# Turning FP4-rounded operands by the DMA crossbar in a cross-attention and FFN kernel

**Profiler page.** How to read it: one execution, slowest core, us unless ns; L and a number is a source line. 1 busy time by engine, 2 the same in 40 slices (tenths; PEclk the granted TensorE clock), 3 DMA queues, 4 the chain that set the end, 5 groups by cost and what they waited for, 6 DMA issues and landing times.

```text
span 277.6 us, 2987 instructions; the slowest of 8 cores (271.0 to 277.6 us)
## 1 busy us (share of the span) xinstructions
PE 217.7 (78%) x992; PEld 132.9 (48%) x992; DVE 205.0 (74%) x285; ACT 106.5 (38%) x183; POOL 167.2 (60%) x112
## 2 busy tenths in 40 slices
PE   7499994099889971099899986999932989949995
PEld 7396883078565830064344433435401855524541
DVE  0208993719999973399889999999683899999314
ACT  1301351127665600276354543722320565623300
POOL 4111650295765830779748878978207997989310
PEclk9658999569999998568888888688875688886888
DMA  5999980000000000000200131220000000000004
GB/s 135 278 272 339 325 305 21 0 0 2 1 0 0 4 0 0 0 0 2 77 0 0 39 115 22 64 104 2 0 0 0 0 2 0 0 0 0 2 0 152
DMA packets 4822, 15.71 MB, mean 57 GB/s; under 512 B 763, under 2 KB 891, under 8 KB 4296
## 3 DMA queue, kind: packets, MB, share of 16 engines
q1 hardware_dynamic: 4288, 15.10, 17.1%
q10 hardware_dynamic: 520, 0.42, 1.0%
HBM read 14.48 MB, written 1.05 MB: 56 GB/s over the span
## 4 chain that ended last, share of the span: by engine, by line
DVE 36%; PE 25%; POOL 17%; issue 16%; DMA 3%; ACT 2%; POOLq 0%; DVEq 0%; ACTq 0%
DVE w_raw L167 7%; POOL w_raw L179 6%; PE tp L526 6%; DVE w_raw L173 5%; DVE w_amax L137 4%; PE sc L666 4%; PE mm L666 4%; POOL w_raw L155 3%; DVE w_rec L145 3%; DMA x_res<-in_x 3%; POOL gu_lo L391 2%; PE sc L541 2%; DVE w_raw L1251 2%; PE sc L598 2%; DVE w_rec L150 2%
## 5 line engine op out<-in xcount | busy, mean ns | idle before, releaser
L643 PE MATMUL sc<-gu_hi,xT 128*128 128x512 f16 (+1 forms) x192 | 66.1, 420 | 5.6 <-ACT w_turned L811 2.4
L526 PE MATMUL tp<-ident,w_raw 128*128 128x128 f32 x176 | 31.3, 321 | 41.1 <-POOL w_raw L179 25.2
L526 PEld LDWEIGHTS tp<-ident,w_raw 128*128 128x128 f32 x176 | 25.1, 165 | 50.7 <-POOL w_raw L179 27.6
L155 POOL TENSOR_TENSOR w_raw<-w_raw,w_rec 128x1024 f32<-128x1024 f32 (+1 forms) x17 | 35.2, 2068 | 15.0 <-DVE w_rec L150 15.0
L179 POOL TENSOR_TENSOR w_raw<-w_raw,w_amax 128x1024 f32<-128x1024 f32 (+1 forms) x17 | 34.3, 2019 | 14.6 <-DVE w_raw L173 14.6
L643 PE MATMUL sc<-gu_lo,xT 128*128 128x512 f16 (+1 forms) x96 | 40.4, 421 | 0.0
L391 POOL TENSOR_TENSOR gu_lo<-w_turned,gu_hi 128x512 f16<-128x512 f32 x22 | 31.6, 1444 | 12.0 <-issue 6.9
L643 PEld LDWEIGHTS sc<-gu_hi,xT 128*128 128x128 f16 x192 | 21.2, 110 | 32.4 <-issue 26.2
L811 ACT ACTIVATE w_turned<-tp 128x512 f32<-128x512 f32 x33 | 19.5, 593 | 38.7 <-PE tp L526 19.8
L167 DVE SCALAR_TENSOR_TENSOR w_raw<-w_sq,w_raw 128x1024 f32<-128x1024 bf16 (+1 forms) x17 | 28.9, 1698 | 0.0
L173 DVE SCALAR_TENSOR_TENSOR w_raw<-w_sq,w_raw 128x1024 f32<-128x1024 bf16 (+1 forms) x17 | 28.0, 1646 | 0.1
(11 more groups left out here) (111 smaller groups left out, 392.2 us busy)
## 6 DMA issues: line engine op xcount, KB each, us to landing
w_raw<-in_ffn_w SPq DMA_DIRECT2D x16, 512.0 KB, 21.0
x_res<-in_x SPq DMA_DIRECT2D x2, 512.0 KB, 12.5
dnT<-in_wkT SPq DMA_DIRECT2D x1, 1024.0 KB, 10.5
gu_lo<-in_wqT SPq DMA_DIRECT2D x1, 1024.0 KB, 15.9
dnT<-in_wvT SPq DMA_DIRECT2D x1, 1024.0 KB, 18.9
wo<-in_woT SPq DMA_DIRECT2D x1, 1024.0 KB, 23.2
out<-x_res SPq DMA_DIRECT2D x4, 256.0 KB, 2.1
bo<-in_b_o ACTq DMA_DIRECT2D x1, 256.0 KB
```

The costliest lines, as they stand in the source:

```text
L155: nc.gpsimd.tensor_tensor(blocks(u.values[n]), blocks(u.values[n]), per_block(u.rec[n]), ALU.mult) \
L526: last = nc.tensor.transpose(bank_of(name)[0:src.shape[1], c * P:(c + 1) * P], src, ident[:, :])
L643: last = nc.tensor.matmul(sc[:, t, 0:width], a[:, c, t * P:(t + 1) * P], w[:, units_[0]:units_[-1] + 1, c * 2 * P:(c + 1) * 2 * P], start= ...
```

**Starting point.**

| what | before |
|---|---|
| time, median of 3 runs (lowest to highest) | 279.44 us (278.86 to 284.03) |
| profiled execution, span of the slowest core | 277.6 us (cores 271.0 to 277.6) |
| TensorE (PE) busy | 217.7 us, 78% |
| VectorE (DVE) busy | 205.0 us, 74% |
| GpSimd (POOL) busy | 167.2 us, 60% |
| ScalarE (ACT) busy | 106.5 us, 38% |
| mean granted TensorE clock, dies 0 and 1 | 0.887, 0.812 of full speed |
| data moved by DMA | 15.71 MB |

**Reference program.**

```python
def fp4_quant_dequant(x):                 # blocks of 16 along the last dim
    scale = max(max(abs(xb)) / 6.0, 1e-12)
    idx = searchsorted(_MID, abs(xb / scale))
    return _GRID[idx] * sign(xb / scale) * scale   # grid 0 .5 1 1.5 2 3 4 6
def fp4_linear(x, w):
    return einsum('bsk,nk->bsn', fp4_quant_dequant(x), fp4_quant_dequant(w))
def _L0_ffn_ref(x, w_gate, w_up, w_down):          # 512 -> 1408 -> 512
    h = silu(fp4_linear(x, w_gate)) * fp4_linear(x, w_up)
    return fp4_linear(h, w_down)
x = x + _L0_xattn_ref(_layernorm(x), ctx, ctx, ...)  # 16 heads, 77 context rows
x = x + _L0_ffn_ref(_layernorm(x), w_gate, w_up, w_down)
```

**Change tried.**

- The rounded values of a unit are split into f16 high (ScalarE) and low (GpSimd) halves before they are turned, in one of two slots of a new tile `half`; a DMA transpose of both halves, issued on SyncE's queue, writes the turned halves. TensorE turns no weights, y or hidden values, and the tile `w_turned` is gone.
- The squares are written as f32 into two PSUM banks (one slot of 1024 columns), not as bf16 into SBUF. They take the place of the two `mm` banks.
- Attention's weighted values and the gate/up sums use the two `tp` banks, in one ring with the fills. Down sums use the four `sc` banks.
- Queries are made for 512 tokens at once; `aT` has two buffers; block inverses are no longer in a ring of 8; scales are split in two calls (`divide`, `inverse`); biases are broadcast in a later place.
- A late weight load waits for the low half of the unit whose place it takes, no longer for the turn.
- All engines' lists of calls are in a new order.

```diff
-def squares(nc, act, u, n):
+def squares(nc, act, u, n, sq):
     act.wait_ge(u.normed, n + 1)
-    need(act, u.rounded, n - 1)
-    nc.scalar.activation(u.sq[n], u.values[n], ACT.Square, scale=ROUND_K ** 0.5).then_inc(u.squared, 1)
+    nc.scalar.activation(sq, u.values[n], ACT.Square, scale=ROUND_K ** 0.5).then_inc(u.squared, 1)
...
-def add_steps(nc, dve, u, n):
+def add_steps(nc, dve, u, n, sq):
     dve.wait_ge(u.squared, n + 1)
-    nc.vector.scalar_tensor_tensor(u.values[n], u.sq[n], ROUND_OFFSET, u.values[n], ALU.add, ALU.add) \
+    nc.vector.scalar_tensor_tensor(u.values[n], sq, ROUND_OFFSET, u.values[n], ALU.add, ALU.add) \
         .then_inc(u.summed, 1)
...
-        gu_hi = sb("gu_hi", [P, IC, KC * 2 * P], F16)
-        gu_lo = sb("gu_lo", [P, IC, KC * 2 * P], F16)
+        gu = sb("gu", [P, IC, 2, 2, D], F16)
+        half = sb("half", [P, HALF_SLOTS, 2 * UW], F16)
-        w_turned = sb("w_turned", [P, 2, KC * P])
-        mm = [ps(f"mm{n}", [P, 512]) for n in range(2)]
+        sq_ps = ps("sq", [P, SQUARE_SLOTS, UW])
...
+        def high_half(act, kind, n):
+            act.wait_ge(kinds[kind].scaled, n + 1)
+            slot, nth = HALVES[kind, n]
+            need(act, half_turned[slot], 16 * nth)
+            nc.scalar.activation(halves_of(kind, n, 0), whole_of(kind, n), ACT.Copy).then_inc(high[kind], 1)
+
+        def low_half(eng, engine, kind, n):
+            eng.wait_ge(high[kind], n + 1)
+            engine.tensor_tensor(halves_of(kind, n, 1), whole_of(kind, n), halves_of(kind, n, 0), ALU.subtract) \
+                .then_inc(low[kind], 1)
+
+        def turn_halves(sp, kind, n, to):
+            sp.wait_ge(low[kind], n + 1)
+            slot = HALVES[kind, n][0]
+            sp.dma_start_transpose(to, half_of(kind, n)).then_inc(half_turned[slot], 16)
-        down_bank = [mm[0][:, :], mm[1][:, :], sc[:, 2, :], sc[:, 3, :]]
+        down_bank = [sc[:, t, :] for t in range(TILES)]
...
+            def load_unit(u):
+                if u >= IC:
+                    sp.wait_ge(low["w"], min(u - 5, IC - 1) + 1)
-            for u in range(IC, UNITS):
-                wait_turned(sp, ("w", piece_slot(unit_pieces(u)[-1])))
-                load_units([u])
+            w_turn(0)
+            w_turn(1)
...
+            y_turn(0)
+            w_turn(6)
+            load_unit(11)
...
+            h_turn(4)
+            h_turn(5)
...
             def gate_up(n, t):
                 width = 2 * P * len(chunk_units(n))
-                wait_copied(pe, ("y", t))
-                pe.wait_ge(w_lo, unit_pieces(chunk_units(n)[-1])[-1] + 1)
-                if n > 0:
-                    pe.wait_ge(h_done, GU[n - 1, t] + 1)
-                else:
-                    pe.wait_ge(sub_done, TILES)
+                wait_half_turned(pe, "y", t)
+                units_, name = chunk_units(n), ("g", n, t)
+                for u in units_:
+                    wait_half_turned(pe, "w", u)
+                next_bank(name)
+                terms = [(a, w, c) for c in range(KC) for a, w in ((0, 0), (0, 1), (1, 0))]
+                for i, (a, w, c) in enumerate(terms):
+                    last = nc.tensor.matmul(bank_of(name)[:, 0:width], yT[:, a, c, t * P:(t + 1) * P],
+                                            gu[:, units_[0]:units_[-1] + 1, :, w, c * P:(c + 1) * P],
+                                            start=(i == 0), stop=(i == len(terms) - 1))
+                last.then_inc(turned, 1)
...
             def down(n, t):
+                if n == 0:
+                    pe.wait_ge(sub_done, TILES)
+                wait_half_turned(pe, "h", n)
+                wait_half_turned(pe, "w", IC + n)
                 for c in chunk_units(n):
-                    wait_copied(pe, ("h", c))
-                    pe.wait_ge(w_lo, 2 * IC + c + 1)
                     for i, (a, w) in enumerate(((0, 0), (0, 1), (1, 0))):
...
-            def low_of_hidden(c):
-                name = ("h", c)
-                dve.wait_ge(h_hi_done, c + 1)
-                nc.vector.tensor_tensor(hT(c, 1), bank_of(name)[:, :], hT(c, 0), ALU.subtract) \
-                    .then_inc(free[FILL[name] % 2], 1)
```

More of the change, by code:

```diff
@@ L93, with __init__ @@
 FILL_ORDER = [
[9 rows of a table removed]
-]
[L104 to L108, removed]
-]
-GU = {name: i for i, name in enumerate(GU_ORDER)}
[11 rows of a table added]
+]
+FILL = {name: (bank, sum(b == bank for _, b in FILL_ORDER[0:f]), f) for f, (name, bank) in enumerate(FILL_ORDER)}
+GU_ORDER = [name[1:] for name, _ in FILL_ORDER if name[0] == "g"]
+GU = {name: i for i, name in enumerate(GU_ORDER)}
+SQUARE_SLOTS = 1
+SQUARE_ORDER = [
[4 rows of a table added]
+]
+SQUARES = {name: (slot, next((other for other, s in reversed(SQUARE_ORDER[0:i]) if s == slot), None))
+           for i, (name, slot) in enumerate(SQUARE_ORDER)}
+HALF_SLOTS = 2
+HALF_ORDER = [
[4 rows of a table added]
+]
+HALVES = {name: (slot, sum(s == slot for _, s in HALF_ORDER[0:i])) for i, (name, slot) in enumerate(HALF_ORDER)}
 class Units:
-    def __init__(self, values, amax, rec, sq, ring, gain, sems):
-        self.values, self.amax, self.rec, self.sq, self.ring, self.gain = values, amax, rec, sq, ring, gain
+    def __init__(self, values, amax, rec, gain, sems):
+        self.values, self.amax, self.rec, self.gain = values, amax, rec, gain
         self.amax_done, self.div_done, self.rec_done, self.normed = sems[0:4]
@@ L245, in program, with units @@
             at += width
-        def units(kind, values, ring, sq, gain):
-            n_max, count = max(v.shape[1] for v in values) // BLK, len(values)
+        def units(kind, values, gain):
             counts = [v.shape[1] // BLK for v in values]
-            amax, rec = sb(f"{kind}_amax", [P, sum(counts)]), sb(f"{kind}_rec", [P, min(ring, count), n_max])
+            amax, rec = [sb(f"{kind}_{n}", [P, sum(counts)]) for n in ("amax", "rec")]
             sems = [sem(f"{kind}_{n}") for n in
                     ("amax_done", "div_done", "rec_done", "normed", "squared", "summed", "rounded", "scaled")]
-            return Units(values, [amax[:, sum(counts[0:n]):sum(counts[0:n + 1])] for n in range(count)],
-                         [rec[:, n % ring, 0:c] for n, c in enumerate(counts)],
-                         [sq[:, n % 2, 0:v.shape[1]] for n, v in enumerate(values)], ring, gain, sems), amax
+            amaxes, recs = [[t[:, sum(counts[0:n]):sum(counts[0:n + 1])] for n in range(len(values))]
+                            for t in (amax, rec)]
+            return Units(values, amaxes, recs, gain, sems), amax
         def flat(ap):
@@ L264, in program @@
         w_units, w_amax = units("w", [flat(w_raw[:, piece_slot(2 * u):piece_slot(unit_pieces(u)[-1]) + 1, :])
[L265 to L269, removed]
+                                 for u in range(UNITS)], None)
@@ L271, in hidden @@
+        y_units, _ = units("y", [x_n[:, e, :] for e in range(TILES)], (-SIXTH * UP, -FLOOR * UP))
+        h_units, _ = units("h", [flat(w_raw[:, chunk_units(n)[0]:chunk_units(n)[-1] + 1, :]) for n in range(NCH)],
+                           (h_scales6[:, 0:1], h_scales6[:, 1:2]))
+        kinds = {"w": w_units, "y": y_units, "h": h_units}
         def hidden(n, t):
             return h_units.values[n].rearrange("p (t c) -> p t c", t=TILES)[:, t, :]
-        def hT(c, part):
-            return gu_hi[:, c, part * TOKENS:(part + 1) * TOKENS]
+        dn = dnT[:, :, :].bitcast(F16).rearrange("p c (h n) -> p c h n", h=2)
@@ new lines, in hT, with hidden_turned, turned_unit @@
+        def hT(n):
+            units_ = chunk_units(n)
+            return gu[:, units_[0]:units_[-1] + 1].rearrange("p u m h n -> p (u m h n)")[:, 0:2 * h_units.values[n].shape[1]]
+        def hidden_turned(c, part, t):
+            n, units_ = c // 2, len(chunk_units(c // 2))
+            at = ((part * TILES + t) * units_ + c % 2) * P
+            return hT(n)[:, at:at + P]
+        def turned_unit(u):
+            to = gu[:, u] if u < IC else dn[:, unit_pieces(u)[0] - 2 * IC:unit_pieces(u)[-1] - 2 * IC + 1]
+            return to.rearrange("p m h (k n) -> p (m h k) n", n=P)
@@ new lines, in half_of, with halves_of, whole_of @@
+        def half_of(kind, n):
+            return half[:, HALVES[kind, n][0], 0:2 * kinds[kind].values[n].shape[1]]
+        def halves_of(kind, n, part):
+            if kind == "w":
+                return half_of(kind, n).rearrange("p (m h n) -> p m h n", h=2, n=D)[:, :, part, :]
+            size = kinds[kind].values[n].shape[1]
+            return half_of(kind, n)[:, part * size:(part + 1) * size]
+        def whole_of(kind, n):
+            values = kinds[kind].values[n]
+            return values.rearrange("p (m n) -> p m n", n=D) if kind == "w" else values
@@ L295, in program @@
+        low = {kind: sem(f"{kind}_low") for kind in kinds}
+        half_turned = [sem(f"half_turned{n}") for n in range(HALF_SLOTS)]
         h_step, h_ready = sem("h_step"), sem("h_ready")
```

(330 more changed lines are left out.)

796 lines of the change are left out of this document (310 added, 486 removed), and 28 rows, old and new, of tables (FILL_ORDER, HALF_ORDER, SQUARE_ORDER).

**Predicted.** The prediction took GpSimd to become the limit, with far less than 240 us unlikely. From 279 us it took 16 (turns), 11 (squares), 5 (GpSimd) and 5 (orders, ring), and added 8 for transfers: 250 us, range 236 to 272.

**After the run.** The edit saved 4.9% of the run time.

| what | after |
|---|---|
| time, median of 4 runs (lowest to highest) | 265.38 us (264.46 to 266.25) |
| ratio to before, 95% interval | 0.9507 (0.9478 to 0.9536) |
| profiled execution, span of the slowest core | 262.6 us (cores 255.6 to 262.6) |
| TensorE busy | 191.0 us, 73% |
| VectorE busy | 163.9 us, 62% |

The kernel is 14 us faster, where 29 were forecast. Some executions take longer, with a lower granted clock on some cores, and every ratio given here leaves those out. Every engine works less (VectorE by 41 us, TensorE by 27, ScalarE by 20, GpSimd by 11), and every engine is busy for a smaller share of a shorter span: so more of the remaining time goes to waits.

A forecast was written before the change was run, and what follows sets the result against it.

The forecast's parts named there:

- the exchange of TensorE's turns for transfers: Weights and hidden values turned by DMA instead of TensorE: 16 us gained on the chain, 8 us charged.
- Squares in PSUM: VectorE's two rounding steps, 12.5% of the chain, 35 us: at 1.14 us each instead of 1.65, 11 us gained.
- 5 more for GpSimd less its new work: GpSimd's low halves speed up, offsetting about 17 us of new low halves; VectorE sheds subtractions: net 5 us gained on the chain.
- Turns off TensorE, 16 us gained: Removing TensorE's 32-bit turns of weights and hidden values gives back their 5.9% of the chain, 16 us.
- Turns by DMA, 8 us charged: Each 512 KB transfer takes an estimated 4 us, mostly hidden; 8 us charged for the few that end a wait.
- New orders and one ring, 5 us gained: One ring, down sums in their own banks and the new orders take 5 us off issue and waits.
- GpSimd becomes the limit: GpSimd, with about 165 to 185 us of work, sets the pace after the change.
- the bound: GpSimd's 165 to 185 us of work hardly starts before 30 us, so far less than 240 us is unlikely.
- The way to be slower: Crossbar turns in one queue take 10 us each, 270 us of queue, kernel about 310 us; slower overall given 0.11.

**Why the prediction was wrong.**

The direction was right, the size was not: 250 us (236 to 272, faster with 0.82) were forecast and 265.38 measured, 14 us gained and not 29. The main cause of the gain is the squares in PSUM: with them alone put back into SBUF, the otherwise unchanged new kernel took 289.13 us, 24 us more, and slower than the 279.5 us of the old one. All the other parts together, the turns by the crossbar among them, cost 9.5 us with the squares in SBUF. Parts of a schedule don't simply add, so these are sizes with the rest as it is; the old kernel with only its squares moved to PSUM was not run, so what the other parts do on top of that stays open. The step of the forecast that failed is the exchange of TensorE's turns for transfers, 16 us gained and 8 us charged (second and third point).

- **Squares in PSUM: right mechanism, size too small.** The forecast took 1.654 us down to 1.14 for the share of the steps on the chain, 11 us, and 5 more for GpSimd less its new work. The step measured 1.21 us, but 24 us of time hang on it in the new kernel. Two things were missed. In the new kernel, the step with both inputs in SBUF takes 1.78 to 1.98 us and not 1.65; and each engine's stretching passes into the other's chain (VectorE 163.9 to 205.4 us busy, GpSimd 156.1 to 178.1, when the squares go back). The trace shows it as collision: a step of 1024 columns that reads its squares from PSUM takes 1.15 to 1.23 us, one that reads both from SBUF anything from 1.2 to 3.0 us. The old kernel had that spread too (least, median and most, in ns, of the same step there):

```profile
L167 DVE SCALAR_TENSOR_TENSOR w_raw<-w_sq,w_raw x17: 1154/1462/2889, 33.7 to 248.4; 128x1024 f32<-128x1024 bf16 x16, 128x512 f32<-128x512 bf16 x1
```

  This agrees with the Trainium skill, page "SBUF — State Buffer", section "SBUF: two separate sides": a VectorE instruction with two SBUF inputs and a GpSimd instruction that reads SBUF lock each other out for a whole instruction.

- **Turns off TensorE, 16 us gained: the step that failed.** The forecast took the turns' 5.9% of the chain as a gain. First, that row is the line of a helper that makes every turn, also those of attention, which stayed. Two of its pieces on the old chain were these (the chain joins the first with 8 turns of weights just ahead of it):

```profile
119.80 1.09 PE L526 MATMUL tp<-ident,att 128*128 128x128 f32 x4
82.83 0.63 PE L526 MATMUL tp<-ident,att 128*128 128x128 f32 x4 [0.27 <-ACT pT L811]
```

  Sorted by what they turn, weights and hidden values hold about 11 of the 16.5 us. Second, TensorE's time was not what the kernel lacked: with 192 such turns of a constant put back on TensorE, the new kernel took about 268 us, 2.5 us more for some 26 us of work on cores at a granted clock of 0.85 to 0.88. (In four of six runs, with 0.78 to 0.80 on some cores, it took 272 to 274.) The turns' place on the old chain was that of a link between two engines, and the link is still there, as a transfer.

- **Turns by DMA, 8 us charged: far too little.** The duration was right, 4.3 us for 512 KB against 4 estimated. The number of them on the chain was not: seven, 29.9 us. There are only two slots for the halves, and the high half of a later unit waits for the turn of an earlier one, 28.9 us in all (17.8 + 7.5 + 3.6). With four slots that wait vanished and the time fell to 258.85 us, 6.5 us less; six of the seven turns left the chain, but GpSimd and the late weight loads behind turns in the same queue took most of their place. The time for which a buffer is held could have been read ahead: four old turns held their PSUM bank for about 1.2 us (0.60 for the turns, 0.59 for the copy out), while a slot of halves is held for the high half, the low half and the transfer, 1.05 + 2.13 + 4.3 = 7.5 us.

- **New orders and one ring, 5 us gained: not seen.** Attention ended 15.5 us later than before. ScalarE's list holds the query copies behind the first high half, which waits for the first weight scales. But with the query copies and the first softmax put early, that softmax began 18 us sooner, attention ended only 1 us sooner, and the kernel took 266.93 us, no less: attention's later steps wait for GpSimd's list through ScalarE's. How the 9.5 us divide between the orders and the turns stays open; the 6.5 us of the slots were measured with the squares in PSUM.

- **GpSimd becomes the limit: in part.** It leads the chain with 29%, up from 17%, and with four slots it has 32%. But it is busy for 59% of the span only; DMA holds 20% of the chain, up from 3% (turns and loads together), and 17% is time in which nothing in the profile is waited for. It worked 156.1 us and not 165 to 185, and it stood idle around each of the three shared maxima (below), which the bound left out.

- **The way to be slower: not met.** Turns took 4.3 us and not 10. The queue was a limit in another way: in its fixed order, late weight loads stood behind turns that waited for low halves.

**What to carry to other kernels.**

Where VectorE and GpSimd work at the same time, an operand of a two-input VectorE instruction that can live in PSUM can be worth far more than the difference of the mean durations on the chain (here 24 us against 11): count the stretching of both engines, over all instructions. An operation moved from a busy engine to a DMA is still a link of the chain; before counting on its being hidden, count its slots and what waits for their release. A row of a helper's line holds everything that the helper does: sort it by tile before taking its share as a gain. An engine with a high busy share (here TensorE, 73%) need not be what the time hangs on: add dummy work to see what its time is worth.

**What the runs showed of the hardware.**

The shared maximum, a reduction over partitions on GpSimd, has long idle times around it. Timeline of GpSimd, kernel after, around the second one (start us, us, engine, line, operation, idle before it in brackets):

```profile
74.68 1.93 POOL L196 TENSOR_TENSOR w_raw<-w_raw,w_amax 128x1024 f32<-128x1024 f32 x1
82.77 0.37 POOL L484 PARTITION_ALL_REDUCE wmax_all<-wmax  x1 [6.16 <-issue]
90.45 2.11 POOL L368 TENSOR_TENSOR half<-w_raw,half 128x1024 f16<-128x1024 f32 x1 [7.32 <-issue]
```

The profile shows the reduction as busy for 0.37 us (spans of such instructions are rough), and GpSimd shows nothing for 6.16 us ahead of it and 7.32 us behind it, while nothing in the profile is waited for. The third has 5.71 and 7.02 us; before the change they were 5.8 us ahead and 6.9 to 7.7 us behind. The idle times around the three add up to 39.2 us before and 44.8 after. In some of them the profile names VectorE as what ended the wait (7.11 and 7.74 us before, 6.93 after), and 11.61 us lie ahead of the first one after, so the sum is not all the maximum's own. No run here took one away, so what that would bring is open.

A turn of 512 KB landed in 4.2 to 4.3 us (medians) in every run with such turns, and one of 256 KB mostly in 3.0 to 3.4 us: most of a small turn's time doesn't go with its size.
